# Attention and four routed trees on one core: the last tree moved from a stage of its own into the attention steps

## The diff under test

All loops are written out. The three trees run one after the other at one group in every 4 slots (`EVERY`), wherever a step ends. The q and k of the second attention follow from slot 150, its tiles from slot 167 at 2.5 slots each, the last tree's transposes, logits and routing from slot 209, each slot of VectorE taking one piece of a generator, and its 12 groups from slot 252, with the same stages and buffers as the other trees. Its gathers add into `xr`, and four additions on GpSimd bring them into `acc`. The attention's transposes keep bank 6 for themselves, the trees and the second attention banks 5 and 7.

```diff
-STAGES = [(0, "x0"), (2, "h0"), (4, "m0"), (5, "x1"), (6, "y0"), (8, "h1"), (10, "m1"), (11, "x2"), (12, "y1"),
-          (14, "h2"), (16, "m2"), (19, "y2")]
...
-FG = 6
-F_PE = "x0 x1 h0 m0 x2 h1 m1 x3 y0 h2 m2 x4 y1 h3 m3 x5 y2 h4 m4 y3 h5 m5 y4 y5".split()
-F_DVE = "x0 x1 x2 m0 x3 m1 y0 x4 m2 y1 x5 m3 y2 m4 y3 m5 y4 y5".split()
-QK_AT = (1, 2, 4, 5, 7, 8, 10, 11)
-ATT_TILES, ATT_FROM = (2, 7, 7, 0), (12, 3, 3, 0)
-ATT_PE, ATT_DVE, ATT_ACT = {"s": 0, "p": 2, "o": 3}, {"s": 0, "o": 4}, {"s": 1, "p": 2}
-def attend(delays, tree, g, at):
-    if tree is not None:
-        return []
-    return [(k, sum(ATT_TILES[:g]) + r) for r in reversed(range(ATT_TILES[g])) for k, d in delays.items()
-            if ATT_FROM[g] + 2 * r + d == at]
+          "yl": 1, "hr": 1, "hh": 1, "hm": 1, "mk": 1, "yy": 1, "st": 16}
+STEPS = NB * NG
+STAGE_AT = {"x": 0, "h": 2, "m": 3, "y": 5}
+EVERY = 4
+QK_FROM, ATT_FROM, ROUTE_FROM, F_FROM = 150, 167, 209, 252
+ATT_PE, ATT_DVE, ATT_ACT = {"s": 0, "p": 2, "o": 4}, {"s": 0, "o": 4}, {"s": 1, "p": 2}
+def slot_of(n, at):
+    return n * SLOTS + at
+def stages(slot_):
+    found = []
+    for what, d in STAGE_AT.items():
+        for first, start, count in ((0, 0, NTREE * GROUPS), (NTREE * GROUPS, F_FROM, GROUPS)):
+            k, rest = divmod(slot_ - start - d, EVERY)
+            if rest == 0 and 0 <= k < count:
+                found.append((what, first + k))
+    return found
+def qk_at(slot_):
+    t, rest = divmod(slot_ - QK_FROM, 2)
+    return [t] if rest == 0 and 0 <= t < 2 * NB else []
+def attend(delays, slot_):
+    return [(k, i) for i in range(NT) for k, d in reversed(delays.items()) if ATT_FROM + 5 * i // 2 + d == slot_]
...
-        end = strip[:].rearrange("p a b -> p (a b)").bitcast(F32)
-        nw_f, nb_f = end[:, 0:NODES], end[:, NODES:2 * NODES]
-        bits_f, work_f = end[:, 1024:3072], end[:, 3072:5120]
+        nw_f, nb_f = flat(xTs[:])[:, 0:NODES], flat(xTs[:])[:, NODES:2 * NODES]
+        yT, bits_f, work_f = flat(yt[:, 0]), flat(yt[:, 1]), flat(yt[:, 2])
...
-        TB = lambda g: BB["m"] if g == NG - 1 else WB
-        FB = (0, 1, 5, 0, 1, 5, 0, 1)
+        FB = (BB["x"], BB["m"])
...
+            def turn(n, last):
+                if n + 2 < last:
+                    t = (n + 2) // GROUPS
+                    if (n + 2) % GROUPS == 0:
+                        sp.wait_ge(S[f"d_ew{t}"], 16)
+                        sp.wait_ge(S["d_sc"], 16 * NT * (t + 1))
                     sp.wait_ge(S["mk"], n + 1 + CREDIT["mk"])
-                    rows(nxt[0], nxt[1], par)
+                    rows(n + 2)
                     block_of = blocks(n + 2)
                     sp.wait_ge(S["yy"], n + 1 + CREDIT["yy"])
-                    weights(block_of, par)
+                    weights(block_of, n % 2)
+                t, m = divmod(n, GROUPS)
                 sp.wait_ge(S["yl"], n + 1 + CREDIT["yl"])
-                sp.dma_start(ys[t][bass.ds(m * GT * P, GT * P), :].rearrange("(t p) c -> p t c", p=P), yl[:]
+                sp.dma_start(ys[t % NTREE][m * GT * P:(m + 1) * GT * P, :].rearrange("(t p) c -> p t c", p=P), yl[:]
                              ).then_inc(S["st"], 16)
             sp.wait_ge(S["d_ew0"], 16)
             sp.wait_ge(S["d_sc"], 16 * NT)
-            for par in range(2):
-                rows(0, par, par)
-                weights(blocks(par), par)
-            for t in range(NTREE):
-                tree(t, t + 1 < NTREE)
-            sp.wait_ge(S["max"], U * NB * NG + CREDIT["max"])
-            sp.dma_start(nw_f, nw[:, TF, :]).then_inc(S["d_n"], 16)
+            for n in range(2):
+                rows(n)
+                weights(blocks(n), n)
+            for n in range(NTREE * GROUPS):
...
+            sp.wait_ge(S["s_ex"], KT)
+            sp.dma_start(nw_f, nw[:, TF, :]).then_inc(S["d_nf"], 16)
             sp.dma_start(nb_f, bass.AP(tensor=nb.tensor, offset=TF * NODES, ap=[[0, P], [1, NODES]])
-                         ).then_inc(S["d_n"], 16)
+                         ).then_inc(S["d_nf"], 16)
+            sp.wait_ge(S["id"], TF + 1)
+            sp.dma_start(ew[0:1, TF * TILES:(TF + 1) * TILES], ewc[0:TILES, TF:TF + 1]).then_inc(S["d_ew3"], 16)
             sp.wait_ge(S["d_ew3"], 16)
-            for q in range(FG):
-                f_weights(sp, q, q, range(GT // 2))
+            sp.wait_ge(S["y_sb"], NT)
+            for n in range(NTREE * GROUPS, NTREE * GROUPS + 2):
+                weights(blocks(n), n % 2)
             sp.wait_ge(S["d_sc"], 16 * NT * (TF + 1))
-            for q in range(FG):
-                f_rows(q, q)
+            for n in range(NTREE * GROUPS, NTREE * GROUPS + 2):
+                rows(n)
+            for n in range(NTREE * GROUPS, (NTREE + 1) * GROUPS):
+                turn(n, (NTREE + 1) * GROUPS)
...
-            pool.wait_ge(S["acc"], NB + CREDIT["acc"])
-            nc.gpsimd.tensor_tensor(acc[:], acc[:], xr[:, :, 0:P], ALU.add).then_inc(S["y_add"], 1)
-            pool.wait_ge(S["y_add"], 1)
             for k in range(NT):
-                fetch(acc[:, k, :], b2, leaf[:, TF, k:k + 1], ALU.add, S["g_b"])
+                fetch(xr[:, k, 0:P], b2, leaf[:, TF, k:k + 1], ALU.add, S["g_b"])
             pool.wait_ge(S["g_b"], 16 * NT * (TF + 1))
-            for q in range(2):
-                pool.wait_ge(FST[q], 16 * (GROUPS // 2) + CREDIT["f_st0"])
+            pool.wait_ge(S["st"], 16 * GROUPS * (NTREE + 1) + CREDIT["st"])
             for k in range(NT):
-                fetch(acc[:, k, :], ys[0], slot[:, TF, k:k + 1], ALU.add, S[f"g_o{k // KT}"])
+                fetch(xr[:, k, 0:P], ys[0], slot[:, TF, k:k + 1], ALU.add, S[f"g_o{k // KT}"])
+            for b in range(NB):
+                pool.wait_ge(S[f"g_o{b}"], 16 * KT)
+                if b < NB - 1:
+                    pool.wait_ge(S["acc"], b + 1 + CREDIT["acc"])
+                part = slice(b * KT, (b + 1) * KT)
+                G.tensor_tensor(acc[:, part], acc[:, part], xr[:, part, 0:P], ALU.add).then_inc(S["y_add"], 1)
...
             def add_out(b):
                 dve.wait_ge(S["pr"], b + 1 + CREDIT["pr"])
-                a = acc[:, bass.ds(b * KT, KT), :]
-                V.tensor_tensor(a, a, bank(TB(NG - 1)).rearrange("p (t c) -> p t c", c=P), ALU.add).then_inc(S["acc"], 1)
+                if b == NB - 1:
+                    dve.wait_ge(S["y_add"], NB)
+                a = acc[:, b * KT:(b + 1) * KT, :]
+                V.tensor_tensor(a, a, bank(WB).rearrange("p (t c) -> p t c", c=P), ALU.add).then_inc(S["acc"], 1)
...
+                for k in range(4):
+                    dve.wait_ge(S["yT_ps"], k + 1)
+                    V.tensor_copy(yT[:, k * NS:(k + 1) * NS], bank(FB[k % 2])).then_inc(S["yT_sb"], 1)
+                    if k % 2:
+                        yield
+                dve.wait_ge(S["d_nf"], 32)
                 then(V.tensor_scalar(nb_f, nb_f, -1.0, None, ALU.mult))
-                route(TF, nb_f, bits_f.bitcast(BF16).rearrange("p (t n) -> p t n", n=NODES), work_f, list(enumerate(FB)))
+                yield
+                yield from route(TF, nb_f, bits_f.bitcast(BF16)[:, 0:NT * NODES].rearrange("p (t n) -> p t n", n=NODES), work_f,
+                                 [(k, FB[k % 2]) for k in range(8)], FB)
...
+                    if at == 2 and g > 0:
+                        normalise(n - 1, b, g - 1)
+                    if at >= LAG and nxt:
+                        row_max(n + 1, (g + 1) % NG, at - LAG)
+                    for k, i in stages(slot_of(n, at)):
+                        stage(k, i)
+                    for k, i in attend(ATT_DVE, slot_of(n, at)):
                         attention(k, i)
+                    if slot_of(n, at) >= ROUTE_FROM:
+                        next(route_f, None)
...
+                                            ACT.Relu if n < NTREE * GROUPS else ACT.Gelu, bias=wt[:, par, i, 2 * P:WROW])
...
-                if t == 0:
+                if t == 2 * NB - 2:
...
             def y_transposed(k):
+                if k < 2:
+                    pe.wait_ge(S["y_sb"], NT)
+                else:
+                    pe.wait_ge(S["yT_sb"], k - 1)
                 for i in range(4):
-                    last = T.transpose(quarter(FB[k], i), xr[:, 4 * k + i, 0:P], ident)
-                last.then_inc(S["xT_ps"], 1)
+                    last = T.transpose(quarter(FB[k % 2], i), xr[:, 4 * k + i, 0:P], ident)
+                last.then_inc(S["yT_ps"], 1)
             def y_logits(k):
-                if k == 0:
-                    pe.wait_ge(S["xnT_sb"], 4 + 4)
-                    pe.wait_ge(S["d_n"], 64)
-                elif k >= 3:
-                    pe.wait_ge(S["bit"], 8 * TF + k - 2)
+                if k < 2:
+                    pe.wait_ge(S["yT_sb"], 4)
+                    pe.wait_ge(S["d_nf"], 32)
+                else:
+                    pe.wait_ge(S["bit"], 8 * TF + k - 1)
...
+            def route_y(after):
+                for k in {0: (0, 1), 1: (2, 3)}.get(after, ()):
```

(216 more changed lines are left out.)

153 lines of the change are left out of this document (35 added, 118 removed), and 2 rows, old and new, of the table S.

## The program it belongs to

```python
def _fff(x, nw, nb, w1, b1, w2, b2, act):
    node = jnp.zeros(x.shape[:2], dtype=jnp.int32)
    for _ in range(DEPTH):                      # 8 levels
        logit = jnp.einsum('bsd,bsd->bs', x, nw[node]) + nb[node]
        node = 2 * node + 1 + (logit > 0).astype(jnp.int32)
    leaf = node - NN
    h = act(jnp.einsum('bsd,bsdl->bsl', x, w1[leaf]) + b1[leaf])
    return jnp.einsum('bsl,bsld->bsd', h, w2[leaf]) + b2[leaf]

def _L0_ffn_ref(x, ...):                        # relu in q, k, v; gelu in f
    xn = (x - mu) / jnp.sqrt(sd + 1e-05)
    q, k, v = (_fff(xn, *w, relu) for w in (q_, k_, v_))
    att = softmax(jnp.einsum('bqd,bkd->bqk', q, k) / sqrt(D))
    y = xn + jnp.einsum('bqk,bkd->bqd', att, v)
    return y + _fff(y, *f_, gelu)

xn = _layernorm(x)
out = x + _L0_attn_ref(xn, w_qkv, w_proj, b_proj, rel_bias_table) + _L0_ffn_ref(xn, ...)
```

## Where the time went without the edit

| what | us |
|---|---|
| time, median of 3 | 752.47 |
| profiled execution, its own time | 751.0 |
| its span | 748.9 |
| TensorE busy, whole span | 576.3 |
| TensorE busy in 240 to 372 us / 372 to 496 us | 126.07 of 132 / 120.83 of 124, granted clock 1.00 |
| TensorE busy in 496 to 525 us | 18.20 of 29, granted clock 0.82 |
| longest wait of TensorE in 470 to 530 us | 9.5, at L1177 |
| TensorE busy in 634 to 659, 659 to 712, 712 to 749 us | 3.19, 39.17, 0.00 |
| ScalarE: Exp at L824 x256, mean of one | 0.603 |
| VectorE: row maximum at L636 x256, mean of one | 0.704, and 0.142 for its accumulator |
| last evacuation of the attention (L880), start | 627.6 |
| 12 groups of the last tree, TensorE to the last store | 659.3 to 709.7 |

### Its profile

How to read it: one execution, slowest core, us unless ns; L and a number is a source line. 1 busy time by engine, 2 the same in 40 slices (tenths; PEclk the granted TensorE clock), 3 DMA queues, 4 the chain that set the end, 5 groups by cost and what they waited for, 6 DMA issues and landing times.

```text
span 748.9 us, 12769 instructions
## 1 busy us (share of the span) xinstructions
PE 576.3 (77%) x3522; PEld 417.0 (56%) x3540; DVE 455.4 (61%) x1036; ACT 299.5 (40%) x703; POOL 254.9 (34%) x239
## 2 busy tenths in 40 slices
PE   1185465999999999999999999994999996174800
PEld 0173332666776667667667676663666674074800
DVE  3979887576676667776667767752656667033500
ACT  4510010655555446546455465471555523021300
POOL 4403667710000768700183000084000000787075
PEclk9786876999999999999999999997999999576955
DMA  7979341444344466744475443121000000779333
GB/s 219 271 164 277 125 118 46 110 128 124 104 113 114 122 170 141 147 113 112 105 146 128 117 110 94 51 36 22 1 0 1 1 15 4 221 173 303 88 46 68
DMA packets 108825, 83.30 MB, mean 111 GB/s; under 512 B 8688, under 2 KB 105840, under 8 KB 108768
## 3 DMA queue, kind: packets, MB, share of 16 engines
q1 hardware_dynamic: 89952, 66.91, 33.0%
q0 software_dynamic: 15104, 12.63, 9.1%
q10 hardware_dynamic: 3712, 3.16, 1.5%
HBM read 58.30 MB, written 24.36 MB: 110 GB/s over the span
## 4 chain that ended last, share of the span: by engine, by line
PE 44%; issue 21%; POOL 7%; DVE 4%; ACT 3%; DMA 2%; SPq 2%; DVEq 0%; POOLq 0%; ACTq 0%
PE ps L1049 7%; PE ps L1026 6%; PE ps L1037 6%; PE ps L1039 6%; PE ps L1106 5%; PE ps L1116 3%; PE ps L1009 3%; POOL acc L417 3%; DVE ps L636 2%; POOL yt L417 2%; PE ps L1100 2%; POOL xs L412 2%; DMA ys<-pt 1%; PE ps L1262 1%; ACT hr L835 1%
## 5 line engine op out<-in xcount | busy, mean ns | idle before, releaser
L636 DVE CUSTOM_DVE_ANT_0 ps<-ps,strip 128x512 f32<-128x512 f32 x256 | 176.9, 704 | 116.7 <-PE ps L1026 112.5
L824 ACT ACTIVATE pt<-ps 128x512 f32<-128x512 f32 x256 | 148.9, 603 | 96.1 <-PE ps L1039 94.1
L412 POOL DMA_INDIRECT xs<-xr,slot x64 | 63.3, 990 | 254.7 <-issue 137.6
L417 POOL DMA_INDIRECT yt<-ys,slot x48 | 74.2, 1547 | 155.3 <-DMA ys<-yl 141.3
L1037 PE MATMUL ps<-qs,km 128*128 128x512 f32 x256 | 121.5, 475 | 3.3 <-ACT pt L824 1.7
L1026 PE MATMUL ps<-km,qs 128*128 128x512 f32 x256 | 108.2, 436 | 11.9 <-DVE qs L619 5.4
L1039 PE MATMUL ps<-u_lo,rev_r 128*128 128x220 f32 (+1 forms) x256 | 74.3, 290 | 0.0
L1039 PE MATMUL ps<-u_hi,rev_r 128*128 128x220 f32 (+1 forms) x256 | 72.8, 284 | 0.0
L1049 PE MATMUL ps<-pt,v_aug 128*32 128x512 f32 x512 | 68.2, 605 | 0.7 <-ACT pt L824 0.7
L1026 PEld LDWEIGHTS ps<-km,qs 128*128 128x128 f32 x256 | 48.7, 194 | 35.0 <-DVE mx L636 27.5
L1037 PEld LDWEIGHTS ps<-qs,km 128*128 128x128 f32 x256 | 48.8, 191 | 17.4 <-ACT pt L824 9.7
(11 more groups left out here) (218 smaller groups left out, 903.5 us busy)
## 6 DMA issues: line engine op xcount, KB each, us to landing
wt<-in_wl SPq DMA_DIRECT2D x144, 128.5 KB
xl<-xs SPq DMA_DIRECT2D x36, 258.0 KB
ys<-yl SPq DMA_DIRECT2D x36, 256.0 KB, 2.8
xs<-mx SPq DMA_DIRECT2D x2, 3096.0 KB, 22.8
strip<-bias_bf SPq DMA_DIRECT2D x1, 3584.0 KB, 36.4
yt<-xs SPq DMA_DIRECT2D x12, 258.0 KB, 5.3
strip<-in_wl SPq DMA_DIRECT2D x24, 128.5 KB, 3.4
strip<-in_wl ACTq DMA_DIRECT2D x24, 128.5 KB, 3.6
```

The lines of the kernel that those rows point to most:

```text
L412: pool.indirect_dma_start(out=xs[t % 2][:, :], out_offset=bass.IndirectOffsetOnAxis(ap=slot[:, t, k:k + 1], axis=0), in_=xr[:, k, :], in_o ...
L417: pool.indirect_dma_start(out=dst, out_offset=None, in_=src[:, :], in_offset=bass.IndirectOffsetOnAxis(ap=idx, axis=0), compute_op=op).the ...
L636: V.tensor_tensor_reduce(out=bank(u % banks), in0=bank(u % banks), in1=strip[:, HG * g + j, b0:b0 + NS], scale=1.0, scalar=LOWEST, op0=ALU ...
L824: A.activation(pt[:, kt % 2, j, :], bank(2 + u % 2), ACT.Exp).then_inc(S["ex"], 1)
```

## Expected

TensorE bounds the steps, then a 121 us serial tail, mostly removed. Last store at 598 + 3 + 32 - 6.5 + 11 + 18 + 6 + 4 = 665 us; gather and output end at 705, loops return 2: 703 us, range 684 to 722.

## Measured

The edit saved 5.0% of the run time.

The changed kernel takes 714.61 us (median of four runs, 711.39 to 716.28) against 751.9 us for the kernel before on the same chips: a ratio of 0.9502, 95% interval 0.9456 to 0.9548. That is 37 us less, within the range forecast, 12 us above the forecast itself.

The account below looks back on a forecast made before the run.

Parts of the forecast that it names:

- TensorE sets the pace: Where the change acts, TensorE bounds the kernel until the sixteenth step ends near 628 us, 96 to 97% busy 240-496 us.
- each added group costs its full 2.66 us: Last tree's groups under the steps: each costs TensorE 2.66 us at full clock, so twelve more add 32 us.
- the table loads cost 18 us: ScalarE, last tree: Gelu between Exp needs a 1.28 us load each way, twelve times; Exp stops 4.0 us, about 18 in all.
- routing, logits and scatter cost 11 + 4 + 6 = 21 us in the steps: Last tree in the steps: transposes, logits and ranks 11 us of TensorE, routing on VectorE 4, waiting for the scatter 6.
- the second attention would wait 3 us instead of 9.5: TensorE's wait at L1177, 9.5 us in the kernel before, was to shrink to about 3 us.
- the final gather stays exposed: After the last store, gather hidden by nothing long enough: 29 us for sixteen issues, 3 ahead, about 8 behind.
- Written-out loops: All loops of the kernel: the freed loop overhead may give back 2 us.

## Looking back

### Why the time came out as it did

**The main cause.** The changed kernel is faster because the 12 groups of the last tree run under the attention steps. Moved behind the steps again, with all else as changed, the kernel took 764.5 us, 1.0204 of the kernel before where the changed kernel took 0.9502 of it: 53 us more, and slower than the kernel before. Under the steps the groups add 37 us: from the first to the last evacuation of the attention's output, the changed kernel takes 517.0 us and the one with the tree behind 479.7. By themselves, on single buffers, they took 71, behind 5 us of the attention's last output. Besides, their last store is now issued 13 us before the attention's last evacuation (670.8 and 684.2 us), so the final gather starts beside the last step: 76 - 37 + 13 = 52 us. The two profiled spans (763.0 and 714.6) differ by 4 us less, because the changed kernel's profiled execution took 3.9 us more ahead of the first evacuation. Routing and scatter also left the serial tail, in which 31.7 us had passed between the last evacuation (627.6 us) and the tree's first transposes (659.3); inside the steps routing with its transposes and logits costs about 22. The kernel with the tree behind the steps is still some 15 us slower than the kernel before; single buffers (71 us for the groups where six buffers took 50) and the shared bank go that way, but no run separates them.

**That TensorE sets the pace: right. That each added group costs its full 2.66 us: too much.** With five groups a step instead of three TensorE was busy 129.07 of 132 us at full clock. A step took 28.7 us with three groups in the kernel before and 33.7 with five in the changed one, 2.5 us for each added group. With no group it took 22.4 us (the kernel with the last tree behind the steps), and TensorE was busy 20.4 of them, so a part of a group's work fills time that was idle. With Relu in place of Gelu, and so without table loads, the 12 groups cost 505.4 - 479.7 = 25.7 us, where the forecast had 32; the table loads bring that to the 37.

**That the table loads cost 18 us: right in kind, too large.** A kernel whose last tree uses Relu, and so loads no table for it, was faster by 9 us (give or take 4), and by 11.6 from the first to the last evacuation of the two traces, which is about one load of 1.28 us or less for each of the 12 groups. The forecast took ScalarE as lost to Exp for both loads of each pair and the four Gelus. The trace shows the load toward Gelu issued ahead of the wait for TensorE, and finished before its input was there; in the groups read, only the load back delays an Exp. The Trainium skill ("ScalarE: Activation LUTs", section "What ACT_TABLE_LOAD costs") gives about 1283 ns for the load and a drain of some 1.38 us, together 2.66 us for each switch. The trace agrees with the first number (mean 1283 ns). It does not show the second here: the load at 605.45 us began 0.03 us after the last Gelu ended, and the next Exp 1.29 us after the start of the load. Twenty-four switches at 2.66 us, the figure of the Trainium skill, would be an estimate of 64 us, five to seven times what the run without them gave back.

**That routing, logits and scatter cost 11 + 4 + 6 = 21 us in the steps: right as a sum, made up otherwise.** With the last tree's routing, transposes and logits left out and the lists of another tree used, the time fell by 22 us (give or take 4), where the forecast had 15 for them. The scatter, which stayed in that kernel and was forecast at 6, was not waited for: the slots behind the routing took 1.5 us and more (steps of 40.8 and 31.0 us), where the forecast had taken 1.07. More than the forecast fell to VectorE: it was busy 14.86 of 17 us while TensorE was at 11.34, as its pieces of up to 1.23 us pushed out the row maxima that TensorE needs before it may reuse a score bank (7.1 us in eight waits); one wait for the one-hot rows took 4.0 us. After it the granted clock stood at 0.54 for 10 us. The Trainium skill ("TensorE: Matmul & The Clock Gate", section "Part 1: The HAM clock gate") says that the gate throttles an engine that has had too little to do; the trace agrees: the fall from 2.4 to 1.2 GHz near 553 us came after the engine had been busy 22.4 of the 32 us from 520 to 552, and 0.50 of the 3 from 550 to 553. How much of the 22 us the clock took alone was not separated.

**That the second attention would wait 3 us instead of 9.5: the step that failed.** The one long wait for the gather did go. But the product with v had been moved into the bank of the weights' transposes (those of the second attention's softmax), so each tile's transposes waited until VectorE had read the tile before: ten waits, 9.2 us. With the product back in bank 6, as in the kernel before, the kernel took 705.0 us, 7 us less, and the wait fell to 1.0. The forecast had no term for the bank that the transposes and the product now share: the new assignment gave the first attention a bank of its own and these two a new dependence. Two users of a bank that alternate wait for the reader between them.

**That the final gather stays exposed: right, some 4 us short.** The forecast had 40 us from the last store's issue to the end, the trace 43.8: the store 2.3, the gather 29.2, the additions on GpSimd behind it 4.6, where the forecast had allowed 8 for landing, additions and output together, then VectorE's addition and the output.

Added up, the last store came at 670.8 us against 665 forecast. By the traces the groups without their table loads cost 6 us less than forecast, the loads 6 less, the bank 6 more, routing and scatter 2 more: 4 us less in sum, where 5 to 6 more were measured. That leaves 10 us. Some 3 of them lie ahead of the first evacuation, where the changed kernel's profiled execution was slower than those of its variants (167.2 us against 163.3 to 164.7). No run assigns the rest. A candidate is the trees q, k and v, for which the forecast had no term: by the steps of 22.4, 28.7 and 33.7 us a group costs 2.1 us at three a step and 2.3 at five, which for 36 groups is an estimate of 6 us. That the total came out near the forecast is so in part luck, as errors of 6 us and more in both directions nearly cancelled.

Written-out loops explain little: the kernel before with nothing but that change took 0.9969 of its time, 2 us, which is what the forecast gave them.

### What to carry to other kernels

A serial stage that leaves the busiest engine idle is worth moving under the main loop even at its full cost in that engine's time: here 37 us under the steps stood for 71 us behind them. What is moved brings its own blockers, so look at each for the longest single instruction that stands between two steps of the pace-setting chain, and cut or spread it. When a change reassigns PSUM banks, list for each bank who writes after whom and who reads in between: a bank that is "own" to one stage may hold two of its users, and ten waits of 0.9 us came from one such pair.

### What the hardware showed that was not expected

A table load is put ahead of the wait of the instruction that needs it, so a load of 1.28 us costs nothing where ScalarE would have waited anyway: the 24 loads of the last tree took 31 us of ScalarE's time, and without them the kernel gained 9 us, or 11.6 between the first and the last evacuation. An indirect gather that adds held GpSimd for 1.54 to 1.57 us per issue, and one that only copies for 0.96, for 128 rows of the same length; at sixteen issues that is an estimate of 9 us of the tail. And issuing can bound a stage in which no engine works hard: for four weight loads whose block number is read first, one row load and one store SyncE's queue needed some 6 us for each group.
